# A fused attention and mixture-of-experts kernel: shorter VectorE steps for the head norms, the keys and the expert weights, and two PSUM copies moved from VectorE to ScalarE

## The chip, the cores and the metric

One NeuronCore of one Trainium2 chip runs the whole program. The metric is the device time of one execution in microseconds (us); less is better. The kernel before has a median of 860.29 us over 3 runs (858.29 to 862.43).

## The reference, cut to what matters

`x` has 32 batch rows of 256 positions by 128 features. Each is layer-normalised, and two blocks read the same normalised input.

```python
xn = layernorm(x)                                  # over the 128 features
# attention: 16 query heads, 4 key/value heads, head size 8
q, k, v = heads(xn @ Wq.T), heads(xn @ Wk.T), heads(xn @ Wv.T)
v = v * sigmoid(heads(xn @ Wg.T))
q, k = q * rsqrt(mean(q*q) + eps), k * rsqrt(mean(k*k) + eps)
q, k = rotary(q) * q_gain, rotary(k)
a1 = causal_softmax(q[:4] @ k[:4].T / 2) @ v[:4]   # the two halves of each head
a2 = causal_softmax(q[4:] @ k[4:].T / 2) @ v[4:]
y = concat([a1 - lam * a2, a1 + lam * a2]) @ Wo.T
# experts: 8 of them, top 2 of a softmax, weights renormalised to sum to one
top_vals, top_idx = top_k(softmax(xn @ Wg8), 2); top_vals /= sum(top_vals)
out = sum_e score_e * (relu(xn @ W1[e] + b1[e]) @ W2[e] + b2[e])
return x + y + out
```

## The kernel before

**Two streams on one core.** The attention stream goes through the batch rows b = 0 to 31 in order. Each b has ten units u = 0 to 9 (two groups of heads by five kinds of score block): TensorE makes the 128 x 1024 scores of unit u + 1 (L598 to L626), ScalarE takes their exponential into `probs` (L817, 1024 columns), and TensorE multiplies `probs` with the values into `pvbank` (L697). The expert stream has 156 tiles of 128 gathered positions in four groups (23, 31, 51 and 51 tiles, of 4, 6, 11 and 11 batch rows), and is laid into the attention stream by a fixed table: from b = 3, unit 5 on, three tiles per ten half units. A tile is transposed (L707, copied by ScalarE at L822), multiplied with W1 (L718 to L720), put through relu by ScalarE (`hh`, L832), its fp16 rest made by VectorE (`hl`, L1303), and multiplied with W2 (L730 to L735, which waits for `hl`), evacuated by ScalarE (L827) and stored.

**Order.** Every engine has its instructions in an order written out by hand. TensorE's short products (transposes of the normalised input, projections, key and query transposes, the transpose of the value sums, of the attention, the output projection) all go through one PSUM bank, `misc`, in a fixed list of turns: a turn starts when the one before it was copied out (semaphore `misc_evacuated`). VectorE does almost all of these copies and everything between them. In step k = 0 to 10 of batch b it does: at k = 0 the tail of b - 1 (`pv_evacuate`, then `normalise`, which waits for the transposes of the sums); layer norm, transposed input and projection of up to two later batches (`rows_work`: k = 0 to 3, and k = 4 to 9 for the second; none from b = 18 on); at k = 1 to 8 the preparation of b + 1 (`squares`, `head_rms`, `rotate`, `k_parts`, `q_parts`, `gates`, copies of the turned keys and queries); at k = 4 and 5 `aT_evacuate` and `final_add` of b - 1; at even k up to three `combine`s, which add gathered expert outputs; and the `hl` of the tiles whose time it is.

**ScalarE's order** is exps(b, u), then the tile work of two half units, then at u = 3 the exponentials for the gates of b + 1 (`prep_exps`).

**Routing.** When the choices of a group are complete (b = 2, 5, 10, 18 at k = 1) VectorE computes each row's slot (`route`), and GpSimd scatters the rows to DRAM by indirect transfers, four for each batch row. The tiles of the group are loaded by SyncE when the last scatter has landed. Gathers of the outputs run on GpSimd too; those of the last group (n = 21 to 31, 44 transfers) wait until every tile is stored. GpSimd also computes the layer norm's `rstd` (L900) between them, in order.

**Numerics that the change touches.** The reciprocal root of the head norms starts from the integer guess 0x5F3759DF and takes three Newton steps of three instructions each on 128 x 40 values (`rsqrt`, L1044 on). The keys are copied from PSUM to `kT` (L1243) and then written twice, masked by `fm_sb`, to `kpad` (L1250); TensorE's query transposes wait for the first, its scores of the next batch for the second.

Of the kernel before, what the change touches and what calls it, by code (L numbers as in the profile page):

```python
# [9 lines left out]
F16 = mybir.dt.float16  # L10
# [38 lines left out]
NEWTON = 3 * 3  # L49
def steps(**counts):  # L50
# [14 lines left out]
SETUP = steps(CONSTANT_ONE=2, IOTA=8, BLANK=2, EGATE=1, MHALF=1, NMAX=1, QMUL_K=T, VALUE_ONES=10, ID16=1, IDB=1, NEG=3, GNEG=1,  # L65
# [59 lines left out]
for table in (GATHER, COMBINE):  # L125
# [14 lines left out]
              COMPARED=1, COUNTED=1, TABLE=1)  # L140
ROUTE_STEPS = ROUTE["TABLE"]
# [41 lines left out]
def moe_attention_kernel(nc, x, w_proj, wo_a, wo_b, gain, lam_col, w1, b1, w2, b2, cos_t, sin_t, gf_mask, ident, causal_neg, out):  # L183
    ctx = ExitStack()
    with ctx:
# [67 lines left out]
        sq = sb("sq", [P, T, QKH * HD])  # L253
# [11 lines left out]
        kT = sb("kT", [P, S], F16)  # L265
# [7 lines left out]
        topf = sb("topf", [P, T, 2])  # L273
        ldiff = sb("ldiff", [P, NB, T])
        eldiff = sb("eldiff", [P, T])
        wden = sb("wden", [P, T])
# [237 lines left out]
        def _(pe):  # L514
# [289 lines left out]
        def _(act):  # L804
# [36 lines left out]

            def prep_exps(b):
                act.wait_ge(top_step, at(b, TOP_STEPS, TOPS["LDIFF"]))
                if b > 0:
                    act.wait_ge(prep_step, at(b - 1, PREP_STEPS, PREP["GATE1"]))
                nc.scalar.activation(egate[:, 0:3:2, :], proj[b % PROJ][:, :, D + 2 * KV:D + 3 * KV], ACT.Exp, scale=-1.0)
                turned = (a.rearrange("p (g f d) -> p g f d", f=2, d=HALF)[:, :, 1, :] for a in (egate[:, 1, :], proj[b % PROJ][:, 0, NPROJ:PW]))
                nc.scalar.activation(*turned, ACT.Exp, scale=-1.0)
                nc.scalar.activation(eldiff[:], ldiff[:, b, :], ACT.Exp).then_inc(prep_exp, 1)
# [117 lines left out]
        def _(dve):  # L967
# [4 lines left out]
            def constants():  # L972
# [554 lines left out]
```

## Time and profile before

| | |
|---|---|
| median of 3 runs | 860.29 us (858.29 to 862.43) |
| the profiled execution | 862.0 us, of which the span of the core's instructions is 860.2 us |
| mean granted TensorE clock | 0.899 of full |
| TensorE matmul, busy | 697.4 us (81% of the span) |
| VectorE, busy | 666.1 us (77%) |
| ScalarE, busy | 488.5 us (57%) |
| GpSimd, busy | 293.7 us (34%) |
| chain of work that ended last | VectorE 41%, TensorE 29%, GpSimd 14%, issue 10%, DMA 3%, ScalarE 2% |

A batch takes 24 to 35 us in the first half of the run and about 21 us from b = 22 on, where no layer norm and projection is left to do. In the rows below, "DVE" is VectorE, "ACT" ScalarE, "PE" TensorE, "POOL" GpSimd. A row of the timeline has start and duration in us, engine, line, output and input, a count, and in brackets how long the engine had stood idle and what released it.

### The profile page before, as it was taken

What the parts mean: (1) busy time and instruction counts of PE and PEld (TensorE: products, weight loads), DVE (VectorE), ACT (ScalarE), POOL (GpSimd) and SP (SyncE); (2) the same over time, 40 slices, a digit from 0 to 9 for tenths busy, and PEclk for the clock granted to TensorE, in tenths of its full rate; (3) what the DMA queues carried; (4) which work ended last, traced back from release to release, by engine and by line L of the source; (5) the groups of instructions that cost most, each with busy time, mean ns of one, the idle gap of its engine ahead of it and who ended that gap; (6) DMA issues with size and microseconds to landing.
All of it is one profiled execution on the core that took longest, in us unless ns stands there. A gap on an engine that the chain in (4) does not pass through costs nothing.

```text
span 860.2 us, 28626 instructions
## 1 busy us (share of the span) xinstructions
PE 697.4 (81%) x10932; PEld 432.7 (50%) x10932; DVE 666.1 (77%) x2582; ACT 488.5 (57%) x894; POOL 293.7 (34%) x302
## 2 busy tenths in 40 slices
PE   3467588878999998886898889878799999999691
PEld 1233344545655565553564555545455555566340
DVE  5888888878888888884879888856478888877743
ACT  0233525546665565664665556656587777788450
POOL 1400561017300345760022220577264331000774
PEclk9676668999998998997999999989899999999765
DMA  5700046564322343423333333444355544341222
GB/s 155 228 2 1 4 136 203 175 208 154 112 100 96 116 137 117 159 85 134 127 125 112 113 119 108 141 148 151 105 187 169 167 159 149 134 140 63 61 83 61
DMA packets 111589, 106.32 MB, mean 124 GB/s; under 512 B 13252, under 2 KB 86100, under 8 KB 111191
## 3 DMA queue, kind: packets, MB, share of 16 engines
q1 hardware_dynamic: 101960, 87.41, 30.6%
q0 software_dynamic: 8192, 16.79, 6.6%
q8 instruction: 89, 1.46, 0.7%
q14 instruction: 52, 0.43, 0.2%
q10 hardware_dynamic: 1296, 0.23, 0.1%
HBM read 25.34 MB, written 33.04 MB: 68 GB/s over the span
## 4 chain that ended last, share of the span: by engine, by line
DVE 41%; PE 29%; POOL 14%; issue 10%; DMA 3%; ACT 2%; SPq 1%; ACTq 1%; POOLq 0%; DVEq 0%
POOL x_slots L913 9%; PE pvbank L697 7%; POOL yg L928 4%; DVE hl L1303 3%; DVE partial L1295 2%; PE misc L574 2%; PE misc L525 2%; DVE xn L1065 2%; DVE pvs L1268 2%; PE misc L544 2%; DVE rt L1056 2%; DVE rt L1054 2%; PE ybank L730 1%; DVE proj L1142 1%; DVE rinv L1058 1%
## 5 line engine op out<-in xcount | busy, mean ns | idle before, releaser
L817 ACT ACTIVATE probs<-sbank 128x1024 f32<-128x1024 f32 x320 | 326.5, 1022 | 93.6 <-PE sbank L618 33.5
L697 PE MATMUL pvbank<-probs,vw 128*32 128x128 f32 (+1 forms) x6144 | 225.0, 276 | 4.9 <-ACT probs L817 4.8
L928 POOL DMA_INDIRECT yg<-y_slots,pos_i x128 | 124.0, 969 | 170.7 <-DMA y_slots<-y_sb 100.4
L697 PEld LDWEIGHTS pvbank<-probs,vw 128*32 128x32 f32 x6144 | 138.1, 116 | 54.4 <-issue 24.7
L913 POOL DMA_INDIRECT x_slots<-xhl,pos_i x128 | 126.4, 988 | 88.7 <-DVE pos_i L1127 51.2
L827 ACT ACTIVATE y_sb<-ybank,y_scale 128x128 f32<-128x128 f32 x156 | 57.4, 368 | 147.3 <-PE ybank L735 143.4
L900 POOL TENSOR_TENSOR rstd<-vare,mhalf 128x2 f32<-128x2 f32 x32 | 22.4, 703 | 298.7 <-DVE vare L1042 298.0
L1303 DVE SCALAR_TENSOR_TENSOR hl<-hbank,hh 128x256 f16<-128x256 f32 x156 | 65.3, 419 | 57.6 <-ACT hh L832 53.8
L822 ACT ACTIVATE xgT<-ybank 128x256 f16<-128x256 f16 x156 | 60.2, 386 | 44.5 <-PE ybank L707 42.3
L832 ACT ACTIVATE hh<-hbank 128x256 f16<-128x256 f32 x156 | 60.0, 384 | 42.2 <-PE hbank L720 42.2
L718 PE MATMUL hbank<-xgT,wst 128*128 128x128 f16 x312 | 62.7, 225 | 0.0
L735 PE MATMUL ybank<-wst,hl 128*128 128x128 f16 x312 | 62.7, 225 | 0.0
L734 PE MATMUL ybank<-wst,hh 128*128 128x128 f16 x312 | 62.6, 225 | 0.0
L733 PE MATMUL ybank<-wst,hh 128*128 128x128 f16 x312 | 62.5, 225 | 0.0
L719 PE MATMUL hbank<-xgT,wst 128*128 128x128 f16 x312 | 62.3, 224 | 0.0
L720 PE MATMUL hbank<-xgT,wst 128*128 128x128 f16 x312 | 62.3, 224 | 0.0
L525 PE MATMUL misc<-wproj_sb,xnT 128*128 128x232 f32 x128 | 37.6, 421 | 25.2 <-DVE xnT L1070 24.8
L707 PE MATMUL ybank<-id,xg 128*128 128x128 f16 x312 | 45.3, 228 | 13.9 <-DMA wst<-wpack 13.9
L1295 DVE SCALAR_TENSOR_TENSOR partial<-yg,gate,partial 128x128 f32<-128x128 f32 x128 | 39.3, 348 | 21.7 <-DMA yg<-y_slots,pos_i 20.6
L574 PE MATMUL misc<-id,pvs 128*128 128x128 f32 x128 | 23.8, 316 | 38.1 <-DVE pvs L1268 38.1
L618 PE MATMUL sbank<-qT,kpad 32*128 32x512 f16 x256 | 51.6, 400 | 0.0
L730 PE MATMUL ybank<-wst,ones_b 128*128 128x128 bf16 x156 | 36.2, 232 | 18.6 <-DVE hl L1303 18.0
(179 smaller groups left out, 1332.7 us busy)
## 6 DMA issues: line engine op xcount, KB each, us to landing
wst<-wpack SPq DMA_DIRECT2D x156, 288.0 KB
xg<-x_slots SPq DMA_DIRECT2D x156, 64.0 KB
y_slots<-y_sb SPq DMA_DIRECT2D x156, 64.0 KB
x_slots<-zeros_h SPq DMA_DIRECT2D x2, 3264.0 KB, 14.4
out_y<-partial SPq DMA_DIRECT2D x32, 128.0 KB
x_slots<-xhl,pos_i POOLq DMA_INDIRECT x128, 2.3
yg<-y_slots,pos_i POOLq DMA_INDIRECT x128
x_slots<-zeros_h SPq DMA_DIRECT2D x1, 1984.0 KB, 12.3
```

Of the source, the lines that this page charges most:

```text
L697: last = pe.matmul(pvbank[32 * r:32 * r + 32, gp, q0:q0 + nq], window, ring[:, c:c + nq], start=(kind == LOW0 and n == 0), stop=(n == 1 an ...
L718: pe.matmul(o, low, xh, start=True, stop=False)
L719: pe.matmul(o, high, xh, start=False, stop=False)
L720: last = pe.matmul(o, high, xl, start=False, stop=True)
L733: pe.matmul(y_of, hh[j % 2][:, c, :], high, start=False, stop=False)
L734: pe.matmul(y_of, hh[j % 2][:, c, :], low, start=False, stop=False)
L735: last = pe.matmul(y_of, hl[j % 2][:, c, :], high, start=False, stop=(c == HC - 1))
L817: nc.scalar.activation(dst[:], src[:], ACT.Exp).then_inc(probs_ready, 1)
L822: nc.scalar.activation(xgT[j % 2][:], x_of, ACT.Copy).then_inc(xT_done, 1)
L913: pool.indirect_dma_start(x_slots[g], bass.IndirectOffsetOnAxis(ap=pos_i[:, k, c:c + 1], axis=0), xhl[:, n % XR, t, :], None).then_inc(x_s ...
L928: pool.indirect_dma_start(yg[n % YG][:, t, k, :], None, y_slots[g], bass.IndirectOffsetOnAxis(ap=pos_i[:, k, c:c + 1], axis=0))\
L1303: dve.scalar_tensor_tensor(out=hl[j % 2][:], in0=h_of, scalar=0.0, in1=hh[j % 2][:], op0=ALU.max, op1=ALU.subtract).then_inc(hl_done, 1)
```

## The change

Five edits, all of them in the attention stream or the routing.

1. `rsqrt`: the three Newton steps become one step of the next order (four instructions) and one Newton step (three). The constants are scaled so that the mean's division by 8 and a factor fall into `qmul` (`ROOT_SCALE`); epsilon becomes a ninth column of `sq` that is set once, so the instruction that formed mean plus epsilon (L1168) is gone and the sum runs over nine values instead of eight.
2. `choose`: the cast of the chosen indices to float (`topf`, L1155) is gone; the comparison reads the integers.
3. Expert weights: their exponential (L849, ScalarE) and the three instructions on 128 x 2 values (L1177, L1181, L1184) leave `prep_exps` and `gates`, and are done once for each of the four groups (`pair_exps` at u = 3, `pair_gates` at k = 7, both in the batch after the group's count).
4. Keys: `kT` is gone. `k_padded` reads the turned keys from PSUM twice, at k = 7 instead of k = 8, and only its second instruction gives the bank free, so the query transposes wait for it. The scores no longer wait for the keys by themselves.
5. `pv_evacuate` (128 x 512) and `aT_evacuate` (128 x 256) move from VectorE to ScalarE: the first behind exps(b, 0), the second at u = 3 ahead of `prep_exps`. The first also waits until the transposes of the previous sums are done.

```diff
+ROOT_SCALE = 3.0 / 8.0 * math.sqrt(HD)
-TOPS = steps(TOP=T, LDIFF=1, INDEX=T, TOPF=1, HOT=1)
+TOPS = steps(TOP=T, LDIFF=1, INDEX=T, HOT=1)
...
+            def pv_evacuate(b):
+                act.wait_ge(pv_done, at(b, UNITS, UNITS + RING))
+                need(act, pvT_psum, at(b, 1, 0))
+                nc.scalar.activation(pvs[:], pvbank[:], ACT.Copy).then_inc(pv_evacuated, 1)
+
+            def aT_evacuate(b):
+                act.wait_ge(aT_psum, at(b, 1, 1))
+                nc.scalar.activation(aT[:], misc[:, 0:S], ACT.Copy).then_inc(misc_evacuated, 1)
...
-                nc.scalar.activation(eldiff[:], ldiff[:, b, :], ACT.Exp).then_inc(prep_exp, 1)
+            def pair_exps(g):
+
+                n0, n1 = BATCH0[g], BATCH0[g + 1]
+                act.wait_ge(top_step, at(n1, TOP_STEPS, 0))
+                nc.scalar.activation(eldiff[:, n0 * T:n1 * T], ldiff[:, n0:n1, :].rearrange("p n t -> p (n t)"), ACT.Exp).then_inc(pair_exp, 1)
...
                     exps(b, u, general)
+                    if u == 0 and b > 0:
+                        pv_evacuate(b - 1)
 
                     tiles(b * HALVES + 2 * u - 1)
                     tiles(b * HALVES + 2 * u)
+                    if u == 3 and b > 0:
+                        aT_evacuate(b - 1)
                     if u == 3 and b < LAST:
                         prep_exps(b + 1)
+                    if u == 3 and b - 1 in COUNT_SLOT:
+                        pair_exps(COUNT_SLOT.index(b - 1))
...
-                dve.tensor_scalar(t1, v, -0.5, None, ALU.mult).then_inc(prep_step, 1)
+                dve.tensor_scalar(t1, v, -0.5 * 9.0 / 64.0, None, ALU.mult).then_inc(prep_step, 1)
...
-                for n in range(NEWTON // 3):
...
+                dve.tensor_tensor(t0, y, y, ALU.mult).then_inc(prep_step, 1)
+                dve.tensor_tensor(t0, t0, v, ALU.mult).then_inc(prep_step, 1)
+                dve.scalar_tensor_tensor(out=t0, in0=t0, scalar=-10.0 / 3.0, in1=t0, op0=ALU.add, op1=ALU.mult).then_inc(prep_step, 1)
+                dve.scalar_tensor_tensor(out=y, in0=t0, scalar=5.0, in1=y, op0=ALU.add, op1=ALU.mult).then_inc(prep_step, 1)
+                dve.tensor_tensor(t0, y, y, ALU.mult).then_inc(prep_step, 1)
+                dve.tensor_tensor(t0, t0, t1, ALU.mult).then_inc(prep_step, 1)
+                dve.scalar_tensor_tensor(out=y, in0=t0, scalar=1.5, in1=y, op0=ALU.add, op1=ALU.mult).then_inc(prep_step, 1)
...
-                dve.tensor_scalar(ms[:], ms[:], 1.0 / HD, RMS_EPS, ALU.mult, ALU.add).then_inc(prep_step, 1)
...
-                dve.tensor_scalar(wden[:], eldiff[:], 1.0, None, ALU.add).then_inc(prep_step, 1)
-                dve.reciprocal(gate[:, 0, two], wden[:]).then_inc(prep_step, 1)
-                dve.tensor_tensor(gate[:, 1, two], gate[:, 0, two], eldiff[:], ALU.mult).then_inc(prep_step, 1)
...
-            def kT_evacuate(b):
+            def k_padded(b):
                 dve.wait_ge(kT_psum, at(b, 1, 1))
-                dve.tensor_copy(kT[:], misc16[:, 0:S]).then_inc(misc_evacuated, 1)
...
+                k = misc16[:, 0:S].rearrange("p (t a k) -> p t a k", t=T, a=2)
                 for f in range(2):
-                    dve.tensor_scalar(keys(pair(b), slice(0, P), slice(0, T), f), k, fm_sb[:, f:f + 1], None, ALU.mult)\
-                       .then_inc(k_ready, 1)
+                    last = dve.tensor_scalar(keys(pair(b), slice(0, P), slice(0, T), f), k, fm_sb[:, f:f + 1], None, ALU.mult)
+                last.then_inc(misc_evacuated, 1)
```

## Rows read from the trace of the kernel before

**Rows 1.** Busy time by engine in a late stretch: us, each engine's busy us (instructions), clock, DMA

```profile
700.00:783.00 83.00, 78.21 (x1388) 49.84 (x1388) 64.99 (x229) 64.55 (x126) 3.88 (x4) 1.00 0.41 140
```

**Rows 2.** Timeline of GpSimd: scatter of the third group, gather of the last

```profile
327.66 1.05 POOL L913 DMA_INDIRECT x_slots<-xhl,pos_i  x1 [8.66 <-DVE pos_i L1127]
...
372.25 0.71 POOL L900 TENSOR_TENSOR rstd<-vare,mhalf 128x2 f32<-128x2 f32 x1 [2.70 <-DVE vare L1042]
...
796.49 0.94 POOL L928 DMA_INDIRECT yg<-y_slots,pos_i  x1 [83.37 <-DMA y_slots<-y_sb]
...
851.75 0.94 POOL L928 DMA_INDIRECT yg<-y_slots,pos_i  x1 [0.30 <-issue]
```

**Rows 3.** Timeline of TensorE: its longest waits

```profile
67.48 1.09 PE L574 MATMUL misc<-id,pvs 128*128 128x128 f32 x4 [6.91 <-DVE pvs L1268]
...
110.18 1.91 PE L525 MATMUL misc<-wproj_sb,xnT 128*128 128x232 f32 x4 [6.27 <-DVE xnT L1070]
...
183.90 0.40 PE L707 MATMUL ybank<-id,xg 128*128 128x128 f16 x2 [2.46 <-DMA wst<-wpack]
...
393.27 0.39 PE L707 MATMUL ybank<-id,xg 128*128 128x128 f16 x2 [6.57 <-DMA wst<-wpack]
```

**Rows 4.** Timeline of TensorE: waits in b = 13 (one row) and b = 15 (four)

```profile
406.21 0.63 PE L574 MATMUL misc<-id,pvs 128*128 128x128 f32 x4 [1.17 <-DVE pvs L1268]
...
454.56 0.63 PE L574 MATMUL misc<-id,pvs 128*128 128x128 f32 x4 [2.05 <-DVE pvs L1268]
...
459.46 1.05 PE L525 MATMUL misc<-wproj_sb,xnT 128*128 128x232 f32 x4 [0.77 <-DVE xnT L1070]
...
463.85 0.44 PE L580 MATMUL misc<-id,an 128*128 128x128 f32 x2 [1.03 <-DVE proj L1142]
465.70 0.23 PE L730 MATMUL ybank<-wst,ones_b 128*128 128x128 bf16 x1 [0.30 <-DVE hl L1303]
```

**Rows 5.** Groups of VectorE's instructions: count, busy us, mean ns, idle before

```profile
L1268 DVE COPY pvs<-pvbank 128x512 f32<-128x512 f32 x32 | 21.9, 684 | 3.1 <-PE pvbank L697 3.1
...
L1054 DVE TENSOR_TENSOR rt<-rinv 128x40 f32<-128x40 f32 x96 | 19.3, 201 | 3.3
...
L1250 DVE TENSOR_SCALAR kpad<-kT,fm_sb 128x256 f16<-128x256 f16 x64 | 15.6, 290 | 1.0
...
L1280 DVE COPY aT<-misc 128x256 f32<-128x256 f32 x32 | 13.4, 419 | 6.5 <-PE misc L580 6.4
...
L1243 DVE COPY kT<-misc 128x256 f16<-128x256 f16 x32 | 9.0, 282 | 0.3
...
L1168 DVE TENSOR_SCALAR ms<-ms 128x40 f32<-128x40 f32 x32 | 6.0, 187 | 1.1
...
L1155 DVE CAST topf<-topi 128x4 f32<-128x4 uint32 x32 | 5.6, 175 | 1.1
...
L1184 DVE TENSOR_TENSOR gate<-gate,eldiff 128x2 f32<-128x2 f32 x32 | 5.2, 161 | 1.1
```

**Rows 6.** Groups of ScalarE's instructions that set the price of a copy

```profile
L817 ACT ACTIVATE probs<-sbank 128x1024 f32<-128x1024 f32 x320 | 326.5, 1022 | 93.6 <-PE sbank L618 33.5 <-PE sbank L609 29.6 <-PE sbank L622 20.7
...
L832 ACT ACTIVATE hh<-hbank 128x256 f16<-128x256 f32 x156 | 60.0, 384 | 42.2 <-PE hbank L720 42.2
```

**Rows 7.** Timeline of ScalarE: exps(b, 0) of b = 13, 15 and 26

```profile
404.03 1.02 ACT L817 ACTIVATE probs<-sbank 128x1024 f32<-128x1024 f32 x1
...
451.50 1.02 ACT L817 ACTIVATE probs<-sbank 128x1024 f32<-128x1024 f32 x1
...
719.61 1.02 ACT L817 ACTIVATE probs<-sbank 128x1024 f32<-128x1024 f32 x1
```

**Rows 8.** Timeline of TensorE in b = 26

```profile
720.92 0.63 PE L574 MATMUL misc<-id,pvs 128*128 128x128 f32 x4 [0.29 <-DVE pvs L1268]
...
728.99 0.23 PE L730 MATMUL ybank<-wst,ones_b 128*128 128x128 bf16 x1 [0.54 <-DVE hl L1303]
...
732.72 0.23 PE L730 MATMUL ybank<-wst,ones_b 128*128 128x128 bf16 x1 [0.43 <-DVE hl L1303]
```

More of the change, by code:

```diff
@@ L272, in moe_attention_kernel @@
         topi = sb("topi", [P, T, 8], U32)
-        topf = sb("topf", [P, T, 2])
         ldiff = sb("ldiff", [P, NB, T])
-        eldiff = sb("eldiff", [P, T])
-        wden = sb("wden", [P, T])
+        eldiff = sb("eldiff", [P, NT])
+        wden = sb("wden", [P, MOST])
         hot = sb("hot", [P, 2, NT, NE], BF16)
@@ L893, in _ @@
                     seq(b, False)
+            pv_evacuate(LAST)
+            aT_evacuate(LAST)
         @block.gpsimd
@@ L984, in constants @@
                 dve.memset(nmaxT[:], 0.0).then_inc(setup, 1)
+                dve.memset(sq[:, :, :, HD:HD + 1], HD * RMS_EPS).then_inc(setup, 1)
                 for t in range(T):
-                    dve.memset(qmul[:, t, H:QKH], 1.0).then_inc(setup, 1)
+                    dve.memset(qmul[:, t, H:QKH], ROOT_SCALE).then_inc(setup, 1)
                 after_setup("BLANK")
@@ L1019, in gains @@
                 for t in range(T):
-                    dve.tensor_scalar(qmul[:, t, 0:H], gsgn[:], SCALE, None, ALU.mult).then_inc(setup, 1)
+                    dve.tensor_scalar(qmul[:, t, 0:H], gsgn[:], SCALE * ROOT_SCALE, None, ALU.mult).then_inc(setup, 1)
             def other_weights():
@@ new lines, in rsqrt @@
+                dve.tensor_tensor(t0, y, y, ALU.mult).then_inc(prep_step, 1)
+                after("RMS_GUESS", 1)
+                dve.tensor_tensor(t0, t0, v, ALU.mult).then_inc(prep_step, 1)
+                after("RMS_GUESS", 2)
+                dve.scalar_tensor_tensor(out=t0, in0=t0, scalar=-10.0 / 3.0, in1=t0, op0=ALU.add, op1=ALU.mult).then_inc(prep_step, 1)
+                after("RMS_GUESS", 3)
+                dve.scalar_tensor_tensor(out=y, in0=t0, scalar=5.0, in1=y, op0=ALU.add, op1=ALU.mult).then_inc(prep_step, 1)
@@ L1061, in ln_apply @@
+                after("THIRD", 0)
+                dve.tensor_tensor(t0, y, y, ALU.mult).then_inc(prep_step, 1)
+                after("THIRD", 1)
+                dve.tensor_tensor(t0, t0, t1, ALU.mult).then_inc(prep_step, 1)
+                after("THIRD", 2)
+                dve.scalar_tensor_tensor(out=y, in0=t0, scalar=1.5, in1=y, op0=ALU.add, op1=ALU.mult).then_inc(prep_step, 1)
             def ln_apply(n):
@@ L1138, in tile_table, with pair_gates @@
                 dve.tensor_scalar(owner_i[:, TILE0[g]:TILE0[g + 1]], owner[:, 0:n], float(NE - 1), None, ALU.min).then_inc(route_step, 1)
+            def pair_gates(g):
+                t0, t1 = T * BATCH0[g], T * BATCH0[g + 1]
+                dve.wait_ge(pair_exp, g + 1)
+                dve.tensor_scalar(wden[:, 0:t1 - t0], eldiff[:, t0:t1], 1.0, None, ALU.add).then_inc(route_step, 1)
+                dve.wait_ge(route_step, at(g, ROUTE_STEPS, ROUTE["GATE_DEN"]))
+                dve.reciprocal(gate[:, 0, t0:t1], wden[:, 0:t1 - t0]).then_inc(route_step, 1)
+                dve.wait_ge(route_step, at(g, ROUTE_STEPS, ROUTE["GATE0"]))
+                dve.tensor_tensor(gate[:, 1, t0:t1], gate[:, 0, t0:t1], eldiff[:, t0:t1], ALU.mult).then_inc(route_step, 1)
             def proj_evacuate(n):
@@ L1414, in routing @@
                         tile_table(g)
+                    if (b, k) == (COUNT_SLOT[g] + 1, 7):
+                        pair_gates(g)
             def seq(b):
```

74 lines of the change are left out of this document (24 added, 50 removed).

## The prediction

> **What bounds the kernel now.** I read three views in this order: busy time by stretch, the timeline of GpSimd and the queues for waits no engine's speed can shorten, and TensorE's own waits batch by batch. No engine is full: even in the late stretch, TensorE is busy 78.2 of 83 us, VectorE 65.0, ScalarE 64.6 [rows 1]. The run is a relay between TensorE and VectorE, so an instruction taken from VectorE is worth what TensorE waits for VectorE behind it, and no more. I therefore don't multiply busy time by 32.
>
> The run has parts where time saved is lost again. GpSimd scatters the third group from 327.7 us on, with only one wait for VectorE in it (2.70 us for `rstd` at 372.25) [rows 2]. TensorE then stands 6.57 us at 393.27 until the first tile of that group is loaded [rows 3]: what TensorE saves between makes that stand longer. The fourth group does the same from about 542 to 615 us. A stand of 2.46 us at 183.90 [rows 3], behind a blocked load, swallows part of b = 4. The end is the gather of the last group: 44 transfers from 796.49 to 851.75, begun by the last stored tile [rows 2]; b = 30 and 31 run beside it. So gains count in b = 0 to 4, 5 to 10, 13 to 17 and, as far as tiles go, 21 to 29.
>
> **The start of a batch (edit 5, first half).** Before, TensorE transposes the value sums once VectorE has copied them: it waits 1.17 us in b = 13 and 2.05 us in b = 15 [rows 4]; eight batches (4, 6 to 9, 15 to 17: two layer norms each) show 2.04 or 2.05, four (11 to 14: one) show 1.17. VectorE comes late because of the layer norm statistics ahead of the copy. ScalarE will copy right behind exps(b, 0). Price: ScalarE takes 1022 ns for 1024 columns and 384 ns for 256 [rows 6], that is 0.83 ns a column, so 0.60 us for 512. In b = 15 exps(b, 0) ends at 451.50 + 1.02 = 452.52 [rows 7], the copy at 453.15, and with the 0.13 us between copy and transposes (as now) TensorE starts at 453.28 instead of 454.56 [rows 4]: 1.28 gained. In b = 13: 404.03 + 1.02 + 0.03 + 0.60 + 0.13 = 405.81 against 406.21, 0.40 gained. In b = 26: 719.61 + 1.78 = 721.39 against 720.92 [rows 7, 8], 0.47 lost. There VectorE was idle and copied sooner than ScalarE can. Behind the copy in ScalarE's queue stand a tile's `xgT` and exps(b, 1), 0.6 us later; TensorE first has 1.2 us of transposes and values to do and then a tile, so I cost that at nothing (0.6 if that cover is gone).
>
> **Shorter VectorE work.** Newton: nine instructions become seven in a chain whose links start 0.235 us apart (201 ns each [rows 5]): 0.47 saved. L1168 takes 187 ns [rows 5], but `hl` or other work overlaps half of it, and the sum over nine values instead of eight costs 0.04: 0.08 net (0.18 where nothing overlaps). `topf` is in a chain: 175 ns [rows 5] and its wait, 0.20 per choice. The three small gate instructions take 161 ns [rows 5] but start 0.07 us apart beside others; 0.22 saved, behind the tile's `hl` in the second half of a batch, where TensorE rarely waits: nothing, except in the first batches. `aT`: 419 ns [rows 5], 0.34 from start to next start. On ScalarE it costs 0.38, less the 0.10 of the removed exponential; it now waits in order for TensorE's transposes of the attention, which wait for VectorE's copy of the projection. TensorE itself stands at that place, so what is queued behind (exps(b, 4)) is not needed before TensorE has done values, scores, a tile and the output projection, 2.5 us; I take nothing, with 1.0 us a batch (one exponential exposed) as the other end. Per group, `pair_gates` adds three instructions four times: 0.5 us each off the path.
>
> **The keys (edit 4).** The query transposes wait today for one 282 ns copy from PSUM; afterwards for two masked writes. From `kT` two of them take 0.48 us together at 290 ns each; a 128 x 256 fp32 copy from PSUM takes 419 [rows 5]. Bounds of the pair from PSUM: 0.48 to 0.75 us, so TensorE's wait grows by 0.20 to 0.47. The fp16 copy out of the same PSUM tile, 282 ns, is the nearest row and no slower than the SBUF reader, so I take 0.20. The bank turn at k = 8 loses 0.40 us of VectorE work in exchange, behind the copy of the queries: nothing.
>
> The Trainium skill ("VectorE: DVE Perf Modes", Why PSUM operands drop a tier, and Rules for kernel authors) speaks against this edit: a PSUM operand costs VectorE its fastest modes, and one should copy to SBUF first if many operations follow. The trace so far doesn't bear out a loss at this size, 282 against 290 ns [rows 5]; by the rule the pair would go towards the dear end. The sum above stands without it.
>
> **The sum**, against the profiled execution's 862.0 us (span 860.2, 1.8 around it; it lies 1.7 above the median of the runs).
> - Setup and b = 0, VectorE alone on the path: twice (0.47 + 0.18 + 0.2 to 0.4 + 0.22) less 0.20 once: -1.9.
> - b = 1: TensorE waits 6.91 us at its start [rows 3] with VectorE late; the copy (0.68) and the transposes (1.09 at this clock, with 0.13) leave VectorE's way, then 0.55 and 0.2: -2.6. b = 2: GpSimd's work on the weights slows VectorE, TensorE waits 6.27 [rows 3]; the start's gain is swallowed: -1.2. b = 3: -1.4. b = 4 up to its middle: -1.7.
> - b = 5: no wait at the start because of the stand at 183.90: -0.5. b = 6 to 9: 1.28 + 0.25 (`hl`) - 0.20 = -1.3 each, because TensorE shows no other wait there: -5.2. b = 10 up to the route: -0.2. So -14.7 when the third scatter starts.
> - The 2.70 us that GpSimd waits [rows 2] shrink by two batches' gains: -1.7.
> - b = 13: 0.40 + 0.08 + 0.47 + 0.3 - 0.20 = -1.1. b = 14, without a combine: -0.6. b = 15 to 17: start 1.28, then TensorE's waits of 0.77, 1.03 and 0.30 [rows 4] shrink by 0.08, 0.47 and 0.30, less 0.20: -1.9 each, -5.7. b = 18 up to the route: -0.1. Together -7.5.
> - b = 21 to 29: +0.47 at each start but the first. The waits of 0.54 and 0.43 for `hl` [rows 8] go, because VectorE is 0.47 + 0.08 + 0.34 quicker up to there; the second exists in b = 23 to 26 only, the first in b = 22 to 27; keys +0.20. So +0.1, four times -0.25, +0.1, +0.7, +0.5, and +0.2 for b = 21: +0.6.
>
> Sum: -1.9 - 6.9 - 5.9 - 1.7 - 7.5 + 0.6 = -23.3. From 862.0 this gives 838.7, from the median 860.3 it gives **837.0 us**.
>
> **The rivals.** Half a per cent, 4.3 us, is what a measurement of this kernel can tell from no change.
> - *VectorE's saving counts in full* in the batches with layer norms. Then each of the 14 or so that count gains copy, wait for the transposes (0.68 + 0.81), 0.55, 0.20 to 0.40, 0.34 and 0.22, about 2.9 us: with setup -43, 817 us. For it: VectorE stands hardly at all in b = 6 to 9. Against: neither does TensorE, apart from the 2.05 us. 0.08.
> - *The gain is halved*: the key pair at 0.75 us (23 batches by 0.27 = 6) and 0.3 us in each of some 20 batches for exps(b, 1) and exps(b, 4) coming late: -11, 849 us. For it: every product of TensorE needs ScalarE's output soon after. 0.20.
> - *Lost in the scatters*: VectorE's gains only lengthen the stands at 393 and 615 us. This needs nearly all gain to lie between routes and stands; 14.7 of my 23.3 lie ahead of the first. 858 us, 0.06.
> - *Slower: ScalarE becomes the link.* Its copy of `aT` waits for TensorE, which waits for VectorE, and exps(b, 4) stands behind. If one exponential (1.02 us [rows 6]) and the copies' 0.38 come to lie on the path in 31 batches, that costs 43 and gives 860.3 - 23.3 + 43 = 880. It decides from 0.75 us a batch. For it: ScalarE has only 18 of 83 us free late in the run [rows 1] and gets 0.9 us more per batch. Against: in b = 26 it stands idle ahead of most of its tile copies. 0.09.
> - My forecast: 0.57, by itself 827 to 845.
>
> **How the numbers follow.** Faster by over 0.5%: 0.57 + 0.08 + 0.20 = 0.85; within: 0.06; slower: 0.09. The range must hold 8 in 10: all of the forecast's, most of the halved case, some of the full one: 823 to 852. Unknown costs: keys 0.27 by 23 batches, 6 up; waits that shrink by VectorE's whole lead, 10 down.
>
> **What the profile afterwards would show.** Right: TensorE's wait ahead of L574 falls from 2.05 to about 0.8 us in b = 6 to 9 and 15 to 17, released by ScalarE; it grows to 0.75 in b = 22 to 29; seven instructions in the root; the pair of key writes near 0.48 us and the query transposes 0.2 us later; the stand near 393 us about 1 to 2 us longer; the last gather as long as before. It would be wrong if exps(b, 1) or exps(b, 4) released values (L697) with more than 0.3 us of waiting in most batches, if the pair took over 0.8 us, or if a longer stand brought TensorE's granted clock down for longer than it does now.

## The result: 832.7 us, 3.2% faster

| | before | after |
|---|---|---|
| median | 860.95 us (858.29 to 862.43, 4 runs) | 832.68 us (831.49 to 833.94, 4 runs) |
| the profiled execution | 862.0 us | 832.06 us, span 830.2 us |
| mean granted TensorE clock | 0.899 | 0.907 |
| VectorE / ScalarE / TensorE busy | 666.1 / 488.5 / 697.4 us | 608.8 / 508.7 / 685.1 us |

The ratio of after to before is 0.9676, 95% interval 0.9656 to 0.9696. The medians differ by 28.3 us; the prediction was 23.3 us of gain and 837.0 us. The page of the profile after, its busy times and its chain by engine:

```profile
PE 685.1 (83%) x10932; PEld 429.7 (52%) x10932; DVE 608.8 (73%) x2275; ACT 508.7 (61%) x930; POOL 295.1 (36%) x302
...
PE 35%; DVE 29%; POOL 15%; issue 12%; ACT 4%; DMA 2%; SPq 1%; ACTq 1%; POOLq 0%; DVEq 0%
```

VectorE lost 57 us of work and the run 30 us. Its share of the chain fell from 41% to 29%, and ScalarE, which took 20 us more, has 4% of it.

**Where the time came from.** Every batch begins with the transposes of the value sums of the one before (L574, the same line in both kernels), and their start times make a common scale. Cumulated difference at the start of a batch in us (negative is sooner), worked out from those rows and from the prediction's own terms:

```
start of b         5      6     10     13     15     18     21     30   end
forecast        -8.8  -10.6  -14.5  -16.8  -19.4  -23.8  -23.9  -23.3  -23.3
measured        -7.0   -6.9  -16.7  -18.5  -21.7  -27.6  -28.5  -29.2  -29.9
```

Ahead of b = 6 the change gave less than forecast, in b = 6 to 9 and b = 13 to 17 more. The lengths by which all kernels are compared below, from start of batch to start of batch, in us:

```
                  to b=6   b=6-9  b=10-12  b=13-17  b=18-21  b=22-28
before            214.1   105.4     86.7    129.3    101.6    144.8
after             207.3    95.6     84.9    120.2    100.5    144.3
```

**The start of a batch.** TensorE's waits at L574, at the transposed input, the attention and the keys in the batches of [rows 4] and [rows 8] (timeline: start, duration, line, count, idle before and its releaser). b = 15 starts at 432.88, b = 26 at 691.48:

```profile
432.88 0.63 PE L574 MATMUL misc<-id,pvs 128*128 128x128 f32 x4 [0.64 <-ACT pvs L843]
437.74 1.05 PE L525 MATMUL misc<-wproj_sb,xnT 128*128 128x232 f32 x4 [0.72 <-DVE xnT L1099]
441.68 0.44 PE L580 MATMUL misc<-id,an 128*128 128x128 f32 x2 [0.58 <-DVE proj L1181]
449.95 0.62 PE L544 MATMUL misc<-id,qp 128*128 128x128 f16 x8 [0.39 <-DVE kpad L1276]
...
691.48 0.63 PE L574 MATMUL misc<-id,pvs 128*128 128x128 f32 x4 [0.64 <-ACT pvs L843]
702.48 0.23 PE L728 MATMUL ybank<-wst,ones_b 128*128 128x128 bf16 x1 [0.24 <-DVE hl L1322]
705.58 0.62 PE L544 MATMUL misc<-id,qp 128*128 128x128 f16 x8 [0.21 <-DVE kpad L1276]
```

In b = 15 the waits of [rows 4] went from 2.05, 0.77 and 1.03 to 0.64, 0.72 and 0.58, the 0.30 for `hl` is gone, and a new one of 0.39 stands at the keys. The batch is 24.76 us long, from 27.09. In b = 26 the start costs 0.64 instead of 0.29 and one of the two `hl` waits is left, at 0.24; a wait of 0.21 at the keys is new there too.

**What ScalarE and VectorE do there.** Timeline of ScalarE at the start of b = 8, and groups of both engines (count, busy us, mean ns, idle before), which answer to [rows 5] and [rows 6]:

```profile
252.90 1.02 ACT L815 ACTIVATE probs<-sbank 128x1024 f32<-128x1024 f32 x1
253.80 0.60 ACT L843 ACTIVATE pvs<-pvbank 128x512 f32<-128x512 f32 x1
254.28 0.40 ACT L820 ACTIVATE xgT<-ybank 128x256 f16<-128x256 f16 x1
```

```profile
L843 ACT ACTIVATE pvs<-pvbank 128x512 f32<-128x512 f32 x32 | 19.2, 601 | 2.1 <-PE pvbank L695 2.1
L847 ACT ACTIVATE aT<-misc 128x256 f32<-128x256 f32 x32 | 12.2, 381 | 25.9 <-PE misc L580 25.9
L1276 DVE TENSOR_SCALAR kpad<-misc,fm_sb 128x256 f16<-128x256 f16 x64 | 19.2, 342 | 0.3 <-PE misc L551 0.2
L1203 DVE TENSOR_REDUCE ms<-sq 128x40 f32<-128x360 f32 x32 | 16.9, 528 | 1.1
```

The copy starts 0.90 us behind the start of a 1.02 us exponential: two instructions of ScalarE overlap by 0.12 us, and the next one by as much again. The Trainium skill ("ScalarE: Activation LUTs", What ACT_TABLE_LOAD costs) gives 186 ns and 0.833 ns a column for an activation with immediate operands, an estimate of 613 ns for 512 columns, and an overlap of about 93 ns between neighbours. The trace agrees within 2% on the first (601 ns) and shows 120 ns for the second.

**Routing and the ends.** GpSimd's rows that answer to [rows 2], and TensorE's longest stands that answer to [rows 3]:

```profile
353.98 0.71 POOL L920 TENSOR_TENSOR rstd<-vare,mhalf 128x2 f32<-128x2 f32 x1 [1.01 <-DVE vare L1063]
...
766.69 0.95 POOL L948 DMA_INDIRECT yg<-y_slots,pos_i  x1 [82.71 <-DMA y_slots<-y_sb]
...
821.79 0.95 POOL L948 DMA_INDIRECT yg<-y_slots,pos_i  x1 [0.30 <-issue]
```

```profile
68.08 0.37 PE L747 MATMUL hbank<-id,peak 128*2 128x128 f32 x1 [3.02 <-DVE ones L1337]
107.28 1.92 PE L525 MATMUL misc<-wproj_sb,xnT 128*128 128x232 f32 x4 [6.09 <-DVE xnT L1099]
176.90 0.29 PE L705 MATMUL ybank<-id,xg 128*128 128x128 f16 x2 [0.98 <-DMA wst<-wpack]
374.83 0.40 PE L705 MATMUL ybank<-id,xg 128*128 128x128 f16 x2 [8.18 <-DMA wst<-wpack]
586.64 0.40 PE L705 MATMUL ybank<-id,xg 128*128 128x128 f16 x2 [3.48 <-DMA wst<-wpack]
```

The scatter's wait for VectorE fell from 2.70 to 1.01 us, the stand behind it grew from 6.57 to 8.18 us, and the last gather takes 55.1 us as before (55.3). The wait of 6.27 us in b = 2 is nearly whole, at 6.09.

**Early batches at half clock.** TensorE in b = 8 from its start to the next projection (windows: us, busy us and instructions of PE, PEld, DVE, ACT, POOL, then granted clock and the DMA's share), before and after:

```profile
266.36:272.00 5.64, 5.64 (x53) 3.49 (x57) 3.68 (x11) 1.18 (x3) 0.03 (x1) 0.50 0.09 28
```

```profile
254.55:260.00 5.45, 4.86 (x67) 3.13 (x67) 5.06 (x20) 3.91 (x7) 1.24 (x2) 1.00 0.39 140
```

Before, the granted clock in the first 6 us of b = 5 to 9 was 0.74, 0.72, 0.72, 0.50 and 0.75; at 0.50 that is the 1.2 GHz level. Afterwards it was 1.00 in all five. TensorE looks fully busy in the first window and got 53 matmuls done; in the second it did 67 and had 0.59 us to spare. This difference was not in the prediction.

### The profile page after: what moved, and what is told of

Same layout as the page of the kernel before. It is cut to its first block, busy times and chain, and to the rows that moved or that the text cites. A ratio compares the mean times of both kernels' runs of the same rounds, so it can differ in the third digit from the quotient of the medians.

```text
span 830.2 us, 28385 instructions
## 1 busy us (share of the span) xinstructions
PE 685.1 (83%) x10932; PEld 429.7 (52%) x10932; DVE 608.8 (73%) x2275; ACT 508.7 (61%) x930; POOL 295.1 (36%) x302
## 4 chain that ended last, share of the span: by engine, by line
PE 35%; DVE 29%; POOL 15%; issue 12%; ACT 4%; DMA 2%; SPq 1%; ACTq 1%; POOLq 0%; DVEq 0%
POOL x_slots L933 10%; PE pvbank L695 8%; POOL yg L948 5%; PE misc L525 3%; DVE hl L1322 3%; PE sbank L618 2%; DVE partial L1314 2%; PE misc L544 2%; PE ybank L728 2%; ACT probs L815 2%; DVE xn L1094 2%; DVE kpad L1276 1%; PE sbank L622 1%; PE hbank L716 1%; PE misc L574 1%
## 5 line engine op out<-in xcount | busy, mean ns | idle before, releaser
L695 PE MATMUL pvbank<-probs,vw 128*32 128x128 f32 (+1 forms) x6144 | 220.3, 272 | 5.3 <-ACT probs L815 5.0
L695 PEld LDWEIGHTS pvbank<-probs,vw 128*32 128x32 f32 x6144 | 135.5, 114 | 52.7 <-issue 22.4
L1322 DVE SCALAR_TENSOR_TENSOR hl<-hbank,hh 128x256 f16<-128x256 f32 x156 | 65.5, 420 | 75.3 <-ACT hh L830 71.4
L525 PE MATMUL misc<-wproj_sb,xnT 128*128 128x232 f32 x128 | 40.8, 450 | 28.5 <-DVE xnT L1099 25.8
L1295 DVE RECIPROCAL pinv<-misc 128x64 f32<-128x64 f32 x32 | 17.8, 556 | 38.0 <-PE misc L574 38.0
L525 PEld LDWEIGHTS misc<-wproj_sb,xnT 128*128 128x128 f32 x128 | 26.1, 227 | 37.3 <-DVE xnT L1099 31.3
```

Source lines behind the costliest of these rows:

```text
L525: pe.matmul(misc[:, t * PW:t * PW + NPROJ], xnT[:, t * P:(t + 1) * P], wproj_sb[:], start=True, stop=True)
L695: last = pe.matmul(pvbank[32 * r:32 * r + 32, gp, q0:q0 + nq], window, ring[:, c:c + nq], start=(kind == LOW0 and n == 0), stop=(n == 1 an ...
L1322: dve.scalar_tensor_tensor(out=hl[j % 2][:], in0=h_of, scalar=0.0, in1=hh[j % 2][:], op0=ALU.max, op1=ALU.subtract).then_inc(hl_done, 1)
```

## The experiments

Ratios are to the kernel before, measured beside each group of experiments on the same chip. Lengths of stretches and batches come from one profiled execution of each kernel. The first part of the run (to b = 6) varies by 2 to 3 us between executions of code that is the same there, so single effects are read from the stretches behind it. Edits 2 and 3 have no experiment of their own.

### Each half alone

`e1_copies` is the kernel before with edit 5 only, `e2_short` the kernel after without it.

```diff
# e1_copies, against before                  (e2_short takes the same lines out of after)
+                    if u == 0 and b > 0:
+                        pv_evacuate(b - 1)          # ScalarE, behind exps(b, 0)
...
+                    if u == 3 and b > 0:
+                        aT_evacuate(b - 1)
...
-                    pv_evacuate(b)                  # VectorE, k = 0
...
-                if k == 4:
-                    aT_evacuate(b)
```

> Edit 5 alone: both PSUM copies on ScalarE, all VectorE arithmetic as before. Theory A (relay and clock): TensorE's start in the batches with two layer norms comes 1.3 to 1.4 us sooner, its wait falls from 2.05 to about 0.65 us and the granted clock in the first 6 us of b = 6 to 9 rises from 0.50-0.75 to 1.00, so this edit gives more than half of the change, -15 to -19 us. Rival B (VectorE's own load is what counts, the start is only where it shows): the copies take 1.0 of the about 2.3 us that VectorE loses per batch, so -9 to -12 us. Late batches (22 to 29) longer by 0.3 to 0.5 us each in both.

> Edits 1 to 4 alone: both copies stay on VectorE. Theory A: the 2.05 us wait at the start of b = 6 to 9 stays, with it the clock of 0.50-0.75 in the first 6 us, and the gain is what the chains in the first half of a batch give where TensorE waits in them, -7 to -12 us. Rival B: VectorE is the bound in b = 1 to 17, 1.3 us less per batch there, -16 to -20 us, and the sum of this and of edit 5 alone is more than the change's 28.

Measured: `e1_copies` 843.82 us (843.12 to 844.72), ratio 0.9801 [0.9780, 0.9822]. `e2_short` 854.46 us (851.19 to 862.96), ratio 0.9949 [0.9921, 0.9977].

```
                  to b=6   b=6-9  b=10-12  b=13-17  b=18-21  b=22-28
e1_copies         210.8    97.9     84.4    123.1    102.7    145.6
e2_short          214.8   101.9     84.8    126.9    100.0    143.9
```

The two copies are worth 17 us, as Theory A expected, and all the shorter work 6 us, a little less than its 7 to 12; both sizes of Rival B are out. The change is mostly edit 5. It pays where layer norms stand ahead of the copy (b = 6 to 9 and 13 to 17: 7.5 and 6.2 us). In b = 22 to 28 it costs 0.12 us a batch, not the 0.3 to 0.5 expected: the start costs 0.35 there, and moving `aT` gives most of it back (`e9_aT_dve` below). In the sum of medians 23.5 of 28.3 us are explained; in the profiled executions (843.8 and 851.8 us) it is 28.4 of 29.9. The executions of `e2_short` spread over 12 us, so whether the halves help each other in the whole run is open at this size. The three longest of them (860.87 to 862.96 us) have the three lowest mean granted clocks (0.880 to 0.890).

### Is it TensorE's clock?

Theory A: the half clock of the early batches cost 3 to 5 us, and the earlier copy gave them back by ending the wait of 2 us. Theory B: VectorE's shorter work and the earlier copy gave them. `e4_busy` is the kernel before with 24 matmuls whose products nobody reads ahead of the wait for the copied value sums, at the starts of b = 6 to 9; `e8_short_busy` is `e2_short` with the same lines.

```diff
+                if 6 <= b + 1 <= 9:
+                    for _ in range(24):
+                        pe.matmul(misc[:, 0:P], idb[:], ones_b[:], start=True, stop=True)
                 pe.wait_ge(pv_evacuated, at(b, 1, 2))
```

> The kernel before, with 24 matmuls of 128 columns whose result nobody reads put into TensorE's wait of 2.05 us at the start of b = 6 to 9 (into the PSUM bank that the transposes then overwrite). Nothing else changes. Theory A (the wait costs once as time and once more as a lower granted clock behind it): the clock in the first 6 us of these four batches goes from 0.50-0.75 to about 1.00, and the kernel is 3 to 5 us faster than before. Rival B (only the wait counts, the clock is hidden by VectorE being late anyway): within 1 us of before.

> Edits 1 to 4 without edit 5, as the second run of the first group, plus the 24 unread matmuls at the starts of b = 6 to 9 that keep TensorE busy. It tells what the granted clock is worth once VectorE is quicker. Theory D (in b = 6 to 9 the half clock and VectorE's length hide one another, so that either alone gives little and both together give their sum): these four batches, 102.0 us with the short work alone and 103.5 with the busy matmuls alone, take 99.5 to 100.5 us. Rival E (the clock is worth nothing there in any case): 101.5 to 102 us.

Measured: `e4_busy` 859.93 us (856.81 to 861.89), ratio 0.9984 [0.9966, 1.0002]: not to be told from no change. `e8_short_busy` 852.07 us (849.74 to 855.06), ratio 0.9889 [0.9862, 0.9916]. In both the clock of b = 6 to 9 was 1.00 throughout. b = 6 to 9 took 103.5 us in `e4_busy` (before 105.4) and 100.3 in `e8_short_busy` (`e2_short` 101.9, where the clock of b = 7 and 9 had already come back by itself). Theory A's 3 to 5 us for `e4_busy` did not come; the 100.3 us lie in Theory D's range. Timeline of TensorE in b = 7 of `e4_busy`, the only two waits of its first 9 us, and the same b = 7 in the kernel after:

```profile
240.40 0.66 PE L577 MATMUL misc<-id,pvs 128*128 128x128 f32 x4 [0.62 <-DVE pvs L1271]
245.26 1.05 PE L525 MATMUL misc<-wproj_sb,xnT 128*128 128x232 f32 x4 [0.69 <-DVE xnT L1073]
```

```profile
231.01 0.63 PE L574 MATMUL misc<-id,pvs 128*128 128x128 f32 x4 [0.64 <-ACT pvs L843]
235.67 1.05 PE L525 MATMUL misc<-wproj_sb,xnT 128*128 128x232 f32 x4 [0.52 <-DVE xnT L1099]
```

In the kernel before this projection starts at 245.98, 5.52 us into the batch, and has no wait in front of it. At full clock TensorE is there sooner and waits 0.69 us for VectorE (4.86 us into the batch). So the half clock cost only 1.9 us in these four batches, because most of it lay on top of VectorE's work. Theory A's size falls, and so does the reading "TensorE shows no other wait there": the wait was hidden, not absent.

Whether the two hide each other is read batch by batch. Length of the batch in us, and granted clock in its first 6 us:

```
                   b=6          b=7          b=8          b=9
before         26.35 0.72   25.90 0.72   27.11 0.50   26.02 0.75
e4_busy        26.00 1.00   25.65 1.00   25.73 1.00   26.12 1.00
e2_short       25.97 0.72   25.15 1.00   25.98 0.72   24.81 1.00
e8_short_busy  25.22 1.00   25.10 1.00   25.16 1.00   24.86 1.00
```

With the long VectorE work a clock of 0.72 or 0.75 costs 0.35, 0.25 and -0.10 us (b = 6, 7 and 9, first row against second); only the 0.50 of b = 8 costs more, 1.38. With the short work 0.72 costs 0.75 and 0.82 us (b = 6 and 8, third row against fourth). The other way round, the short work gains 0.38 us in b = 6 at 0.72 and 0.78 with the clock at 1.00. Over all four batches this does not show: the short work alone gives 3.5 us, the matmuls alone 1.9, both together 5.0, because in `e2_short` two of the four batches had the full clock without any help. Why they had it is not shown.

With the copies alone the clock is back too (`e1_copies`, 1.00 in b = 6 to 9). Its 7.5 us can be made up of three starts of 1.4 us, the 1.9 us and a remainder of 1.3 us, which four times the 0.34 us of `aT` would fill; this split is worked out, not measured. The shorter work then adds 2.3 us.

The same experiment shows that a lower clock need not cost anything. Windows over b = 15, before and `e4_busy`, then `e2_short` and `e8_short_busy`:

```profile
454.56:481.65 27.09, 22.85 (x370) 14.63 (x371) 23.68 (x98) 15.98 (x31) 5.40 (x7) 1.00 0.32 110
```

```profile
455.99:483.14 27.15, 24.23 (x371) 15.39 (x371) 23.64 (x98) 16.20 (x31) 5.42 (x7) 0.94 0.34 115
```

```profile
448.84:475.12 26.28, 22.66 (x370) 14.61 (x371) 22.45 (x89) 15.86 (x30) 5.41 (x7) 0.99 0.33 113
```

```profile
446.33:473.20 26.87, 23.89 (x371) 15.41 (x371) 22.56 (x89) 15.86 (x30) 5.28 (x7) 0.94 0.34 114
```

The first 6 us of b = 15 to 17 went at 0.72 in `e4_busy` and at 1.00 before; the batches are as long (27.15 and 27.09 us for b = 15), because TensorE's waits for VectorE of 0.77 and 1.03 us [rows 4] shrank to none and 0.49. With the shorter VectorE work less was left to hide behind: 26.28 us at 1.00 in `e2_short`, 26.87 with the first 6 us at 0.75 in `e8_short_busy`.

### The keys alone undone

```diff
# e3_keys, against after: edit 4 undone
-            def k_padded(b):                     # two reads of PSUM, k = 7
+            def kT_evacuate(b):                  # one copy at k = 7
+                dve.tensor_copy(kT[:], misc16[:, 0:S]).then_inc(misc_evacuated, 1)
+            def k_padded(b):                     # from kT, k = 8
...
+                pe.wait_ge(k_ready, at(b, 2, 2))
```

> The changed kernel with edit 4 undone: turned keys copied once to SBUF, the two masked writes later. The wait of TensorE ahead of the query transposes (L544), 0.21 to 0.47 us in most batches of the changed kernel, goes; 0.2 us of VectorE comes back at k = 8. Theory A (this wait is on the path from b = 3 to 29): 3 to 6 us faster than the changed kernel. Rival B (VectorE's load counts): 0 to 4 us slower than the changed kernel.

Measured: 824.79 us (818.23 to 828.33), ratio 0.9562 [0.9523, 0.9602], whose interval lies below that of the change. Edit 4 costs about 8 us by the medians and 5.5 us by the profiled executions (826.5 to 832.1), where Theory A expected 3 to 6; Rival B expected the opposite sign. The groups of VectorE in `e3_keys` stand against L1276 above, and the query transposes of b = 15 against the wait of 0.39 us at 449.95:

```profile
L1285 DVE TENSOR_SCALAR kpad<-kT,fm_sb 128x256 f16<-128x256 f16 x64 | 15.9, 290 | 0.9
...
L1278 DVE COPY kT<-misc 128x256 f16<-128x256 f16 x32 | 9.0, 281 | 0.7 <-PE misc L553 0.6
```

```profile
445.13 0.62 PE L546 MATMUL misc<-id,qp 128*128 128x128 f16 x8
```

With `kT` they start 16.75 us into the batch without a wait; with edit 4 17.07 us into it. The pair from PSUM takes 0.60 us, one read 342 ns instead of 290. Most of the price is the later release of the bank: two reads at 290 ns each, 0.48 us together as the prediction has them, would still end 0.20 us behind one copy of 0.28. The price is 0.32 us in b = 15 and 0.28 in b = 25, and it is paid in nearly every batch: b = 6 to 9 take 94.4 us instead of 95.6, b = 13 to 17 118.7 instead of 120.2, b = 22 to 28 142.2 instead of 144.3. In b = 18 to 21, around the last scatter, it takes 1.8 us more in that execution, which these runs don't explain.

### Who copies the value sums, and when

`e5_pvfirst` puts ScalarE's copy ahead of exps(b, 0) instead of behind it. `e6_late` gives it back to VectorE from b = 22 on, where VectorE has no layer norms.

```diff
# e5_pvfirst
+                    if u == 0 and b > 0:
+                        pv_evacuate(b - 1)
                     exps(b, u, general)
-                    if u == 0 and b > 0:
-                        pv_evacuate(b - 1)
# e6_late
-                    if u == 0 and b > 0:
+                    if u == 0 and 0 < b < 22:
...
+                    if b + 1 >= 22:
+                        pv_evacuate(b)             # VectorE, k = 0
```

> The changed kernel with the copy of the value sums ahead of exps(b, 0) in ScalarE's order, not behind it. Theory A (TensorE's wait of 0.64 us for this copy at every start is on the path): the transposes start about 0.5 us sooner, part of it is given back because exps(b, 0) and exps(b, 1) come later; 3 to 9 us faster than the changed kernel. Rival C (ScalarE's exponentials are the tighter link): TensorE's values then wait for exps(b, 0) and (b, 1) by as much, within 2 us of the changed kernel or slower.

> The changed kernel, but from b = 22 on VectorE copies the value sums again (ScalarE does up to b = 21). Theory A: in these batches VectorE stands idle ahead of the copy and is 0.35 us sooner than ScalarE, so 8 starts give -2.5 to -3 us against the changed kernel. Rival B (VectorE's load counts): 0.6 us more VectorE work per batch, 0 to +3 us.

Measured: `e5_pvfirst` 826.42 us (825.54 to 827.03), 0.9596 [0.9573, 0.9620]; `e6_late` 827.64 us (824.61 to 830.46), 0.9611 [0.9586, 0.9636]. b = 22 to 28 take 142.1 and 142.0 us instead of 144.3; the rest of both lies mostly ahead of b = 6 and is no effect of `e6_late`, which has the same code there as the change. Timelines of ScalarE and of TensorE in `e5_pvfirst`, start of b = 25:

```profile
664.72 0.60 ACT L843 ACTIVATE pvs<-pvbank 128x512 f32<-128x512 f32 x1 [0.22 <-PE pvbank L695]
665.22 1.02 ACT L815 ACTIVATE probs<-sbank 128x1024 f32<-128x1024 f32 x1
```

```profile
665.47 0.63 PE L574 MATMUL misc<-id,pvs 128*128 128x128 f32 x4
```

TensorE no longer waits at its transposes, but the exponential comes 0.5 us later, which shows as a wait of 0.20 us at its next products (666.29); so half of the 0.64 us is won. Both ways win the same, 0.3 us a batch. Of `e5_pvfirst` 3 to 9 us were expected and 6.3 came. Of `e6_late` 2.5 to 3 were expected; 2.3 came in b = 22 to 28, and 5.0 by the medians, which its edit alone does not explain. In b = 13 to 17 the order makes no difference (119.6 against 120.2): there the wait goes over to the transposed input (1.03 us instead of 0.72 in b = 15).

### The attention's copy, and the root

```diff
# e9_aT_dve: aT_evacuate back on VectorE (k = 4), the rest as after
# e11_three_steps: three plain Newton steps of three instructions, the rest as after
-                dve.tensor_scalar(t1, v, -0.5 * 9.0 / 64.0, None, ALU.mult).then_inc(prep_step, 1)
+                dve.tensor_scalar(t1, v, -0.5, None, ALU.mult).then_inc(prep_step, 1)
...
+                for n in range(3):
...
```

> The changed kernel with the copy of the turned attention (128 x 256) back on VectorE, the value sums still on ScalarE. Theory A: 0.34 us come back onto VectorE's chain ahead of a tile's hl, where TensorE waited in b = 11 to 17 and 22 to 27 and not elsewhere: 3 to 6 us slower than the changed kernel. Rival F (ScalarE standing in order for the transposes of the attention costs as much as the copy saves): within 1.5 us.

> The changed kernel with three plain Newton steps (nine instructions) again, the epsilon column kept; no other part is touched. Theory A: 0.47 us come back where TensorE waits for VectorE behind the root: in b = 11 to 17 (0.3 to 0.47 each), little in b = 6 to 9 and 22 to 29 (0 to 0.2 each); 3 to 6 us slower than the changed kernel. Rival B (VectorE's load counts everywhere): 10 to 12 us.

Measured: `e9_aT_dve` 839.59 us (835.87 to 842.20), 0.9749 [0.9720, 0.9778]: without the move of `aT` the change is worth 6.9 us less by the medians (expected 3 to 6) and 4.4 by the profiled executions. `e11_three_steps` 834.88 us (833.29 to 837.37), 0.9701 [0.9681, 0.9722]: the two spared instructions are worth 2.2 us (expected 3 to 6), and the interval overlaps that of the change. By stretches the picture is clearer:

```
                  b=6-9  b=13-17  b=22-28     (after: 95.6  120.2  144.3)
e9_aT_dve          96.3    121.3    145.9
e11_three_steps    96.3    122.0    147.1
```

The root's 0.47 us shows as it was forecast in b = 15 (the attention's transposes stand 9.25 us into the batch instead of 8.80) and also in b = 22 to 28, 0.4 us a batch, where only 0 to 0.2 were expected. The three stretches add up to 5.4 us; ahead of b = 6 and in b = 18 to 21 this execution is 2.6 us shorter than that of the change, which these experiments don't explain. `aT` is worth 0.2 us a batch in all three stretches, also in b = 6 to 9, where nothing was expected. ScalarE's wait in front of its copy of `aT` costs nothing that these runs show, though it is 25.9 us in all (waits of ScalarE in the kernel after: us, times, longest):

```profile
ACT aT L847 <- PE misc L580: 25.9, 12, 9.7
...
ACT pvs L843 <- PE pvbank L695: 2.1, 3, 0.8
```

### Combinations

`e7_both` is `e3_keys` with `e5_pvfirst`, `e10_keys_late` is `e3_keys` with `e6_late`, `e12_all` all three.

```diff
# e12_all, ScalarE at u = 0, with kT and k_ready back
+                    if u == 0 and 0 < b < 22:
+                        pv_evacuate(b - 1)
                     exps(b, u, general)
```

> Two improvements together: edit 4 undone (keys through kT) and the value sums copied ahead of exps(b, 0). Each alone gave about 6 to 8 us against the changed kernel. If the two waits (0.64 us at the start, 0.2 to 0.5 us ahead of the query transposes) lie at different places of the batch, they add: 10 to 13 us faster than the changed kernel, 820 to 823 us, and b = 22 to 28 take 139.9 to 140.3 us (144.28 in the changed kernel, 142.1 with either). Rival: after one of them ScalarE is the tighter link and the second gives less than half.

> Edit 4 undone, and from b = 22 on VectorE copies the value sums. In b = 22 to 28 each alone gave 2.1 and 2.3 us; together 139.7 to 140.5 us if they add. Whole kernel 8 to 11 us faster than the changed kernel.

> Edit 4 undone, value sums ahead of exps(b, 0) up to b = 21, by VectorE from b = 22 on. Up to b = 21 as the first of this group, from there as the second: equal to the first within 2 us, since in the late batches both orders gave the same 2.2 us.

```
                median  (range)              ratio    95%                b=13-17  b=22-28
e7_both         817.56  (815.33 to 825.33)   0.9491   0.9469 to 0.9513     118.1    140.3
e10_keys_late   821.67  (814.59 to 825.68)   0.9526   0.9491 to 0.9561     118.6    139.9
e12_all         820.85  (816.85 to 823.65)   0.9523   0.9498 to 0.9549     118.1    139.8
```

In b = 22 to 28 the gains add: 2.1 us for the keys and 2.2 or 2.3 for the start give 4.0 to 4.4. The best version by the median, `e7_both`, lies 15 us below the change, 2 us more than the 10 to 13 expected; its profiled execution is its longest, 825.33 us. `e12_all` was expected within 2 us of it and has a median 3.3 us above; between the three the intervals overlap, and from b = 6 to 28 every stretch of `e7_both` and `e12_all` agrees within 0.5 us. Windows over b = 22 to 28, after and `e7_both`:

```profile
608.45:752.73 144.28, 134.66 (x2394) 85.80 (x2395) 103.93 (x345) 115.70 (x226) 33.47 (x35) 1.00 0.47 153
```

```profile
605.84:746.00 140.16, 134.84 (x2394) 85.77 (x2394) 104.68 (x353) 116.31 (x225) 33.53 (x35) 1.00 0.48 158
```

TensorE does the same work in 4 us less; only its waits went.

## Why the prediction was right, and where it was not

The measured 832.7 us lie 4.3 us below the forecast of 837.0 and inside its range of 823 to 852. The path that the prediction named, TensorE's waits for VectorE, is the right one; the way there has one wrong step and some wrong sizes.

**Right as stated, or near it.** ScalarE releases L574. In the batches with two layer norms the start gains 1.41 us (forecast 1.28), in those with one 0.53 (0.40), in b = 22 to 28 it loses 0.35 (0.47): the 0.12 to 0.13 us between is the overlap of ScalarE's instructions, which made its copy that much earlier everywhere. The root's chain is 0.47 us shorter (from 2.09 to 1.62 us between the start of the guess and that of the last instruction; forecast 0.47), a choice 0.20 (0.20), `aT` 0.34. GpSimd's wait shrank by 1.69 us (1.7), the stand behind the third scatter grew by 1.6 us (1 to 2), the last gather did not move. ScalarE did not become the link: TensorE's waits for `probs` ahead of the values are 5.0 us in the whole run, and 4.8 before. "Lost in the scatters" fell with the 16.7 us already won at b = 10.

**Mis-sized terms.** The keys: the wait grew by 0.3 us a batch, not by 0.20. Both ends given, 0.48 and 0.75 us for the pair, hold the measured 0.60; the choice of the low end was wrong, since the fp16 *copy* out of PSUM (282 ns) was a poor stand-in for a *multiplication* out of PSUM (342 ns). The Trainium skill's warning ("VectorE: DVE Perf Modes", Why PSUM operands drop a tier, and Rules for kernel authors), that one operation with a PSUM operand loses VectorE's fastest modes and that repeated readers should go through SBUF, is borne out by the runs: 342 against 290 ns, and edit 4 undone is faster, for the most part because the copy gives the bank free sooner. L1168: from the start of the squares to the next `hl` VectorE needs 0.96 us instead of 1.13 in b = 13, so 0.17 us and not 0.08:

```profile
409.18 0.48 DVE L1164 TENSOR_TENSOR sq<-proj 128x320 f32<-128x320 f32 x1
409.69 0.49 DVE L1166 TENSOR_REDUCE ms<-sq 128x40 f32<-128x320 f32 x1
410.22 0.18 DVE L1168 TENSOR_SCALAR ms<-ms 128x40 f32<-128x40 f32 x1
410.31 0.42 DVE L1303 SCALAR_TENSOR_TENSOR hl<-hbank,hh 128x256 f16<-128x256 f32 x1
```

```profile
390.73 0.48 DVE L1201 TENSOR_TENSOR sq<-proj 128x320 f32<-128x320 f32 x1
391.25 0.53 DVE L1203 TENSOR_REDUCE ms<-sq 128x40 f32<-128x360 f32 x1
391.69 0.41 DVE L1322 SCALAR_TENSOR_TENSOR hl<-hbank,hh 128x256 f16<-128x256 f32 x1
```

The longer sum no longer has an instruction behind it that needs its result, and the next one starts 0.44 us behind its start. The small gate instructions, costed at nothing, give 0.16 us between the query transposes and the next projection in b = 15 to 17. In b = 13 to 17 the sum is 2.1 us too small: -9.15 measured from start to start, -7.0 forecast. Four starts by 0.13, three times 0.16 and five times 0.09, less five times the 0.1 of the keys, are an estimate of 1.0 us of this; the other 1.1 us, mostly in b = 14 and 17, are not assigned.

**The step that failed.** "b = 6 to 9: -1.3 each, because TensorE shows no other wait there": -5.2 forecast; from the start of b = 6 to that of b = 10, which leaves out the first of the four starts, the forecast is -3.9 and the measurement -9.8. TensorE showed no other wait because it went at 0.50 to 0.75 of its clock in the first 6 us of these batches, and that hid its wait for VectorE: with the clock at 1.00 and the same VectorE work a wait of 0.69 us stands there (`e4_busy`). When the copy came sooner the clock came back (`e1_copies`), and the shorter VectorE work was worth 2.3 us more. The clock alone was worth 1.9 us; the rest of the difference of 5.9 us, some 4, is for the most part VectorE work that the prediction took to be covered. The rival "VectorE's saving counts in full" is wrong too: it asked for 43 us.

**Too much, ahead of b = 6.** -10.6 forecast at its start, -6.9 measured. TensorE's wait of 6.91 us in b = 1 was replaced by one of 3.02 us for VectorE's weight work 5 us later, so part of the gain there only changed its place. From the start of b = 1 to that of b = 3 the changed kernel takes 66.0 us and `e6_late`, with the same code there, 65.5, where the kernel before takes 64.5: nothing is gained between these starts. The profiled executions of `e3_keys`, `e5_pvfirst` and `e6_late`, which have the same early edits but for keys or order, stand at -8.1, -9.3 and -9.8 against the kernel before, so up to 3 us of this is the execution, and which batch fell short is not settled. This miss and that of b = 6 to 9 partly cancel: that the sum came out nearer than its terms is luck.

## What to carry to other kernels

Where TensorE shows no waits, look at its granted clock before calling it the bound: at a lowered clock its own slowness can cover the engine that it would wait for. Each of the two then pays less than it does once the other is mended: here 0.38 against 0.78 us a batch for the shorter work, 0.35 against 0.75 for the clock (b = 6). Move a copy to the engine that can do it soonest at that place in its order, and place it by place: the same copy gained 1.4 us a batch where VectorE had layer norms ahead of it and lost 0.35 us where VectorE was idle. An intermediate copy that frees a bank early can be worth more than the instruction it costs, above all when it makes the readers cheaper.

## What the runs showed of the hardware that was not expected

- A VectorE multiplication of 128 x 256 fp16 values by a per-partition factor takes 342 ns out of PSUM and 290 ns out of SBUF, while the plain fp16 copy out of PSUM takes 282 ns.
- Two neighbouring instructions of ScalarE overlap by 0.12 us, so in the order of its queue a copy of 601 ns puts off what follows by 0.48 us (253.80 to 254.28).
- Matmuls put in at b = 6 to 9 kept the clock at 1.00 there, and the same kernel had 0.72 in the first 6 us of b = 15 to 17, where the kernel before has 1.00. What decides that was not settled: `e2_short`, with nothing put in, had 0.50 in b = 16. In `e4_busy` it cost no time (27.15 against 27.09 us for b = 15); with the shorter VectorE work b = 16 took 27.56 us at 0.50, while b = 15 took 26.28 at 1.00.
